# A 4-bit feed-forward stage: rounding sum of the activation one step later, block maxima in PSUM, silu's table loaded ahead

**Trace summary.** How to read it: one execution, slowest core, us unless ns; L and a number is a source line. 1 busy time by engine, 2 the same in 40 slices (tenths; PEclk the granted TensorE clock), 3 DMA queues, 4 the chain that set the end, 5 groups by cost and what they waited for, 6 DMA issues and landing times.

```text
span 622.2 us, 10702 instructions
## 1 busy us (share of the span) xinstructions
PE 410.5 (66%) x3780; PEld 269.7 (43%) x3781; DVE 331.4 (53%) x666; ACT 224.6 (36%) x362; POOL 122.6 (20%) x133
## 2 busy tenths in 40 slices
PE   6281578688878493797788856066567675267765
PEld 6250144345444241464566645033345464145544
DVE  3646855477766342635335466554235453358881
ACT  2264144355544262232122214032431322356642
POOL 1705000000000003000720048500000001335541
PEclk9777577799888797779799966558587786589995
DMA  5013416111114401000123211000000000000000
GB/s 170 2 45 112 152 69 173 64 73 66 65 63 126 178 1 55 1 1 1 46 81 99 81 55 38 8 1 2 1 2 3 2 3 2 1 0 9 17 18 25
DMA packets 25494, 29.72 MB, mean 48 GB/s; under 512 B 2408, under 2 KB 20072, under 8 KB 25200
## 3 DMA queue, kind: packets, MB, share of 16 engines
q1 hardware_dynamic: 24432, 27.11, 13.6%
q0 software_dynamic: 1024, 2.10, 1.1%
HBM read 19.60 MB, written 9.44 MB: 47 GB/s over the span
## 4 chain that ended last, share of the span: by engine, by line
PE 41%; DVE 20%; DMA 15%; issue 8%; ACT 8%; POOL 5%; SPq 2%; DVEq 1%; ACTq 0%; PEldq 0%; POOLq 0%
DMA arena<-arena 13%; PE ps L1157 5%; PE ps L554 4%; PE ps L570 3%; POOL arena L1116 3%; PE ps L1302 3%; PE ps L1494 2%; PE ps L1471 2%; PE ps L539 2%; PE ps L1149 2%; DVE xn L335 2%; PE ps L1485 2%; SPq L420 2%; ACT arena L1563 1%; POOL lnt L324 1%
## 5 line engine op out<-in xcount | busy, mean ns | idle before, releaser
L667 DVE TENSOR_REDUCE arena<-ps 128x2 f32<-128x512 f32 x128 | 82.6, 686 | 49.7 <-PE ps L539 49.0
L780 ACT ACTIVATE arena<-ps 128x1024 f32<-128x1024 f32 x64 | 65.5, 1024 | 89.0 <-PE ps L554 88.7
L554 PE MATMUL ps<-arena 128*128 128x256 bf16 x256 | 43.7, 299 | 36.1 <-DMA arena<-arena 36.1
L539 PE MATMUL ps<-arena 96*128 96x256 bf16 x256 | 47.9, 312 | 16.3 <-DMA arena<-k_parts 10.1
L554 PEld LDWEIGHTS ps<-arena 128*128 128x128 bf16 x256 | 23.2, 103 | 50.7 <-issue 27.3
L570 PE MATMUL ps<-arena 128*32 128x256 f32 x512 | 44.3, 420 | 1.4 <-ACT arena L780 1.0
L539 PEld LDWEIGHTS ps<-arena 96*128 96x128 bf16 x256 | 25.4, 108 | 30.0 <-DVE arena L667 12.2
L1157 PE MATMUL ps<-hT,weights 128*128 128x512 f32 (+1 forms) x64 | 33.8, 667 | 0.0
L1116 POOL DMA_INDIRECT arena<-slot_results,arena x16 | 19.7, 1232 | 53.4 <-DMA slot_results<-arena 48.8
L349 PE MATMUL ps<-ident,xn 128*128 128x128 f32 x32 | 10.5, 446 | 29.8 <-DVE xn L335 29.8
L1665 POOL TENSOR_TENSOR x<-x,arena 128x256 f32<-128x256 f32 x8 | 5.8, 729 | 121.1 <-DVE arena L1633 121.1
(11 more groups left out here) (246 smaller groups left out, 859.8 us busy)
## 6 DMA issues: line engine op xcount, KB each, us to landing
arena<-q_parts SPq DMA_DIRECT2D x16, 288.0 KB
arena<-k_parts SPq DMA_DIRECT2D x48, 96.0 KB
weights<-in_wgu SPq DMA_DIRECT2D x1, 2048.0 KB, 16.2
slots<-zeros SPq DMA_DIRECT2D x8, 256.0 KB, 8.4
arena<-slots SPq DMA_DIRECT2D x16, 128.0 KB, 2.2
slot_results<-arena SPq DMA_DIRECT2D x16, 128.0 KB, 1.8
q_parts<-arena SPq DMA_DIRECT2D x8, 192.0 KB, 2.6
k_parts<-arena SPq DMA_DIRECT2D x8, 192.0 KB, 5.5
```

Of the source, the lines that this page charges most:

```text
L539: mm = pe.matmul(ps_nat[n % 2][:, c * w:(c + 1) * w], stack_q[p][0:KNAT, hd, qt * P:(qt + 1) * P], stack_k[p][0:KNAT, hd, k0:k0 + w], star ...
L554: mm = pe.matmul(ps_t[u % 2][:, c * w:(c + 1) * w], stack_k[p][:, hd, kt * P:(kt + 1) * P], stack_q[p][:, hd, q0:q0 + nq], start=True, sto ...
L667: dve.tensor_reduce(mx[hf][:, qt, w * g:w * (g + 1)], ps_nat[n % 2].rearrange("p (h k) -> p h k", h=w), AX_X, ALU.max).then_inc(s["nat_rea ...
L780: act.activation(prob[u % 2], ps_t[u % 2], ACT.Exp, scale=SCALE).then_inc(s["exp"], 1)
```

**Timings so far.**

| | us |
|---|---|
| time, median of 3 runs (lowest, highest) | 617.85 (616.81, 619.58) |
| the profiled execution's own time | 623.89 |
| span of its profile | 622.2 |
| last stage in it, from the first `normal` (L1874) to the end of the last `add` (L1950) | 535.9 to 619.7 |
| TensorE, VectorE, ScalarE, GpSimd busy over the span | 410.5, 331.4, 224.6, 122.6 |
| mean of one rounding sum `a_sum` (L2004, VectorE) in the last stage | 1.00 |
| last stage's table load on ScalarE (L1903) | 1.28, from 545.48 |
| first `gate_up` (L1827), which the first silu waits for | 544.66 to 549.06 |

**Computes.**

```python
def fp4_quant_dequant(x):              # BLOCK = 16
    xb = x.reshape(shape[:-1] + (shape[-1] // BLOCK, BLOCK))
    scale = jnp.max(jnp.abs(xb), axis=-1, keepdims=True) / 6.0
    scale = jnp.maximum(scale, jnp.float32(1e-12))
    xn = xb / scale
    idx = jnp.searchsorted(_MID, jnp.abs(xn))
    q = _GRID[idx] * jnp.sign(xn) * scale
    return q.reshape(shape)

def fp4_linear(x, w):
    return jnp.einsum('bsk,nk->bsn', fp4_quant_dequant(x), fp4_quant_dequant(w))
...
    gate = fp4_linear(x, w_gate)       # 128 -> 352
    y = fp4_linear(x, w_up)            # 128 -> 352
    h = jax.nn.silu(gate) * y
    return fp4_linear(h, w_down)       # 352 -> 128
...
h = _layernorm(x, axis=-1) * (1 + cb) + sb
x = x + gb * _L1_ffn_ref(h, L1_ffn_w_gate, L1_ffn_w_up, L1_ffn_w_down)
```

**Change tried.** The rounding sum `a_sum(a)` moves from the end of VectorE's step a+2 into step a+3, between the product by the up half and the maxima of that product; for the last pair, in a step without either, it stands behind the `add` of that step. GpSimd's `a_out` follows one step later, ahead of `h_out`. In ScalarE's step silu(s-1) is issued ahead of a_magic(s-2) and no longer behind it. The block maxima `f_max` are one buffer in the PSUM bank of `F_H` in place of four in SBUF. A one-column silu into an unused column of `weights` stands at the head of `act_ffn`.

```diff
--- before.py
+++ after.py
@@ -1685,7 +1685,8 @@
         f_magic = [r.take(PW, BF16) for _ in range(2)]
         h_norm, h_sum = ([r.take(PP) for _ in range(3)] for _ in range(2))
         NBK = (PW + PP) // QB
-        f_max, f_scale, f_inv = ([r.take(NBK) for _ in range(4)] for _ in range(3))
+        f_scale, f_inv = ([r.take(NBK) for _ in range(4)] for _ in range(2))
+        silu_warm = weights[:, 5376:5377]
         f_silu, f_act, f_sq, f_q = ([r.take(PW) for _ in range(2)] for _ in range(4))
         f_norm, f_sum = ([r.take(PW) for _ in range(2)] for _ in range(2))
         aT = [r.take(6 * P).rearrange("p (t f n) -> p t f n", t=2, f=3) for _ in range(2)]
@@ -1780,7 +1781,7 @@
                     diagonal(b + 2)
 
         F_XT, F_QT = ps[:, 0, 0:PP], ps[:, 0, PP:2 * PP]
-        F_H = ps[:, 1, 0:PP]
+        F_H, f_max = ps[:, 1, 0:PP], ps[:, 1, PP:PP + NBK]
         FGU = ps[:, 2:6, :].rearrange("p (t a) n -> p t a n", t=2)
         FB = ps[:, 6:8, :]
         F_Y = FB[:, :, 3 * P:4 * P]
@@ -1919,6 +1920,7 @@
                 rest_ = W1 - 2 * P
                 act.activation(aT[t % 2][0:rest_, :, 2, :], FB[0:rest_, :, 2 * P:3 * P], ACT.Copy).then_inc(f["aT"], 1)
 
+            act.activation(silu_warm, ident[:, 0:1], ACT.Silu)
             act.wait_ge(f["ready"], 2)
             normal(0)
             normal(1)
@@ -1932,10 +1934,10 @@
                     q_T(s - 1)
                 if s < NPAIR:
                     h_magic_(s)
+                if 0 <= s - 1 < NPAIR:
+                    silu(s - 1)
                 if 0 <= s - 2 < NPAIR:
                     a_magic(s - 2)
-                if 0 <= s - 1 < NPAIR:
-                    silu(s - 1)
                 if 0 <= s - 3 < NPAIR:
                     a_T(s - 3)
 
@@ -1948,6 +1950,12 @@
                 dve.wait_ge(f["down"], f["down0"] + t + 1)
                 xt = x[:, 2 * t:2 * t + 2, :]
                 dve.tensor_tensor(xt, F_Y, xt, ALU.add).then_inc(f["added"], 1)
+
+            def a_sum(a):
+                dve.wait_ge(f["a_magic"], a + 1)
+                if a >= 2:
+                    dve.wait_ge(f["aq"], a - 1)
+                dve.tensor_tensor(f_sum[a % 2], f_magic[a % 2], f_norm[a % 2], ALU.subtract).then_inc(f["a_sum"], 1)
 
             dve.wait_ge(ln[3]["root"], ln[3]["root0"] + 1)
             dve.scalar_tensor_tensor(nmr, lnt[:, 1, :], -1.0, lnt[:, 7, :], ALU.mult, ALU.mult).then_inc(f["ready"], 1)
@@ -1961,7 +1969,7 @@
                         dve.wait_ge(f["h_mm"], h + 1)
                         if s >= 4:
                             dve.wait_ge(f["hq"], s - 3)
-                        dve.tensor_reduce(f_max[q][:, HB], blocks_of(F_H), AX_X, ALU.max, apply_absolute_value=True)\
+                        dve.tensor_reduce(f_max[:, HB], blocks_of(F_H), AX_X, ALU.max, apply_absolute_value=True)\
                            .then_inc(f["max"], 1)
                     if with_a:
                         dve.wait_ge(f["silu"], f["silu0"] + a + 1)
@@ -1969,14 +1977,17 @@
                             dve.wait_ge(f["a_norm"], a - 1)
                         dve.tensor_tensor(pairs(f_act[a % 2]), pairs(f_silu[a % 2]), FGU[:, :, 1, 0:W1], ALU.mult)\
                            .then_inc(f["act"], 1)
+                    if 0 <= s - 3 < NPAIR:
+                        a_sum(s - 3)
+                    if with_a:
                         dve.wait_ge(f["act"], f["act0"] + a + 1)
                         if s >= 6:
                             dve.wait_ge(f["aq"], a - 3)
-                        dve.tensor_reduce(f_max[q][:, AB], blocks_of(f_act[a % 2]), AX_X, ALU.max,
+                        dve.tensor_reduce(f_max[:, AB], blocks_of(f_act[a % 2]), AX_X, ALU.max,
                                           apply_absolute_value=True).then_inc(f["max"], 1)
                     done = min(s + 1, NPAIR) + max(0, min(s - 1, NPAIR))
                     dve.wait_ge(f["max"], done)
-                    dve.tensor_scalar(f_scale[q][:, cols], f_max[q][:, cols], 1.0 / 6.0, 1e-12, ALU.mult, ALU.max)\
+                    dve.tensor_scalar(f_scale[q][:, cols], f_max[:, cols], 1.0 / 6.0, 1e-12, ALU.mult, ALU.max)\
                        .then_inc(f["inv"], 1)
                     dve.wait_ge(f["inv"], 2 * s + 1)
                     dve.reciprocal(f_inv[q][:, cols], f_scale[q][:, cols]).then_inc(f["inv"], 1)
@@ -1997,12 +2008,8 @@
                         dve.wait_ge(f["hq"], h - 2)
                     dve.tensor_tensor(h_sum[h % 3], h_magic[h % 2], h_norm[h % 3], ALU.subtract)\
                        .then_inc(f["h_sum"], 1)
-                if with_a:
-                    dve.wait_ge(f["a_magic"], a + 1)
-                    if a >= 2:
-                        dve.wait_ge(f["aq"], a - 1)
-                    dve.tensor_tensor(f_sum[a % 2], f_magic[a % 2], f_norm[a % 2], ALU.subtract)\
-                       .then_inc(f["a_sum"], 1)
+                if not n and 0 <= s - 3 < NPAIR:
+                    a_sum(s - 3)
 
         def pool_ffn(pool):
             f = ffn
@@ -2028,11 +2035,11 @@
                     .then_inc(f["aq"], 1)
 
             pool.memset(f_base, BASE).then_inc(f["ready"], 1)
-            for s in range(NPAIR + 2):
+            for s in range(NPAIR + 3):
+                if s >= 3:
+                    a_out(s - 3)
                 if s < NPAIR:
                     h_out(s)
-                if s >= 2:
-                    a_out(s - 2)
 
         def sp_out(sp):
             with sp.Fori(0, NPAIR) as t:
```

**Outcome.** Run time went up by 2.1%.

| | before | after |
|---|---|---|
| median of all 6 runs, us (lowest, highest) | 618.76 (616.81, 626.68) | 632.82 (627.58, 638.72) |
| span of the profiled execution, us | 622.2 | 632.5 |
| last stage in it, first `normal` to the end of the last `add`, us | 535.9 to 619.7, 83.8 | 529.6 to 630.0, 100.3 |
| starts of the eight `gate_up`, us from the first `normal` | 8.8, 15.5, 22.0, 32.4, 40.4, 48.3, 55.1, 62.4 | 8.8, 16.0, 22.5, 34.7, 45.2, 56.0, 64.1, 72.5 |
| from the start of the last `gate_up` to the end of the last `add`, us | 21.4 | 27.8 |

The changed kernel is slower: the ratio of the times is 1.0209, 95% interval 1.0149 to 1.0268. The ratio leaves out one slow run of each kernel, the highest in the table, which took over 1.5% longer than the fastest of its kernel. Each profile is one execution.

The account below looks back on a forecast made before the run. The prediction took the last stage to set the end, with VectorE's loop and the TensorE-ScalarE loop binding about equally. Rounds 7.7 us plus tail 3.9 gave 11.6 us more, so 629.5 us, 8 times in 10 between 622 and 639.

Parts of the forecast that it names:

- Two loops bind about equally: Last stage: VectorE's step of 7.8 us and the round through TensorE and ScalarE of 7.99 us; the second grows.
- the 7.7 of the sum: Rounds to the gate_ups of pairs 3 to 7: four gain about 1.66 us each, the last about 1.1; 7.7 us.
- The tail grows by 3.9 us: Last pair: a_out, 1.53 + 1.38 us, and the sum, 1.00, now stand ahead of its transposes and down; 3.9 us.
- VectorE's loop is relieved: VectorE's step: sum no longer waits, scale operation of 0.89 us shrinks; off the path if the second loop is longer.
- silu's table load costs nothing: ScalarE, start of the last stage: the load lies within the wait for the first gate_up; nothing added.
- The later sum itself was taken as free: VectorE, last stage: the sum's later place was given a cost in the last pair alone, within the tail's 3.9 us.
- A lower clock widens the range upward: TensorE: more idle time could lower its granted clock in some steps; range widened upward, no time in the sum.
- The term for the rounds: a_magic between silu and the copy, in the rounds to the gate_ups of pairs 3 to 7: 7.7 us.
- the 11.6 us of the sum: Whole kernel: 7.7 us in the rounds plus 3.9 us in the tail, giving 629.5 us.
- The strongest way to the other side: VectorE's loop alone binds, ScalarE's longer queue is absorbed; some 1.1 us saved in six steps, 611 us; chance of faster 0.10.

Follow-up runs that it names:

- both moves: Changed kernel with a_magic put back ahead of silu and the last pair's sum issued ahead of the add of the pair before: 626.40 us, ratio 1.0143.

**Why the prediction was right, and what it left out.**

The main cause is the order of ScalarE's queue: `a_magic` now stands between silu and the copy of `a_T`, in the loop from one `gate_up` to the next. Made alone in the kernel before, this exchange took 634.77 us, a ratio of 1.0292 (1.0212 to 1.0372), as much as the whole change, which went from 618.76 to 632.82 us. Put back alone in the changed kernel, it left 627.64 us and took 7.2 of the 16.5 us by which the last stage had grown. Both figures hold the wait itself, 1.36 us a round, and time that TensorE spent at its lower clock: of the 13.4 us that the exchange alone added to the last stage, some 6.3 are `gate_up` and `down` that ran slower. The last pair's sum behind the `add` costs 3.8 us more. The rest, 5.6 us, comes with the sum's later place, most of it as a lower granted clock. These shares are those of one way to take the change apart; alone in the kernel before, the exchange is worth 13.4 us of the stage and the later sum 5.9.

- **Two loops bind about equally, and the one through TensorE and ScalarE grows.** The mechanism held and the size missed. Shortening VectorE's step by the maxima in PSUM, with the order and the sum as before, left the rounds to pairs 4, 5 and 6 at 7.98, 7.88 and 6.76 us, so the other loop did bind there. The prediction added `a_magic`'s whole 1.66 us to each of four rounds and 1.1 to a fifth. But `down` waited 2.32 us for the copy where it had waited 0.96, and with `gate_up` and `down` at the full clock a round grew by as much: 8.13 us for 6.76 to pair 6, and with the exchange alone 9.23 for 7.88 to pair 5. With the order put back the round to pair 3 shrank by 0.13 us only and that to pair 7 not at all. That the stage still shrank by 7.2 us, close to the 7.7 of the sum, is in part luck: 1.9 us of it are `gate_up` and `down` back at a higher clock.
- **The tail grows by 3.9 us, since the last pair's sum waits for the `add` of the pair before.** This held almost exactly. The last two `add` are 9.81 us apart after the change and 6.01 before it; with the sum ahead of the `add` again they are 6.01 apart, and the stage of the kernel with both moves is 3.75 us shorter than that with ScalarE's order alone. The tail as a whole, from the last `gate_up`, grew by 6.4 us; 2.4 more of that are this `gate_up`, 5.06 us for 2.63.
- **VectorE's loop is relieved, and that brings nothing.** The result is right and the picture is not. The sum was to wait no longer; it still waited 0.70 us for `a_magic` in seven of eight pairs (1.16 to 1.44 us before), as silu now runs ahead of `a_magic`. With ScalarE's order put back it didn't wait at all. The scale operation did shrink from 0.89 to 0.22 us, but VectorE kept the hold: `a_norm` went from 0.88 to a mean of 1.47 us beside GpSimd's multiplication. The Trainium skill says in "SBUF — State Buffer", section "SBUF: two separate sides", that VectorE and GpSimd share a pair of ports as an exclusive lock for a whole instruction, which VectorE's instructions need in a 2-port mode or, against a GpSimd instruction that reads SBUF, with two SBUF inputs. The trace agrees: the scale operation from SBUF took 1.03 us beside GpSimd's multiplication and ended with it, and 0.20 away from it; from PSUM it took 0.22, also beside that multiplication. `a_norm`, with two SBUF inputs, took 1.81 beside it and 0.88 away from it.
- **With the order of before, the same relief shows in the trace.** The maxima in PSUM and the early table load alone, in the kernel before, made the last stage 4.1 us shorter (79.7 us for 83.8), 0.6 us of it by the clock; the times don't settle it (ratio 0.9952, 0.9899 to 1.0004). Beside the later sum the stage was 89.4 us with them and 89.7 without, but the former had 1.2 us more of the lower clock. In the steps of the middle pairs they brought nothing there: the scale operation and `a_norm` took 0.22 and 1.81 us with them, 0.82 and 1.22 without. That silu's table load costs nothing fits the trace: the first silu started 0.04 us behind the end of the first `gate_up` both with the load at its old place and with it ahead. The load was not tried by itself.
- **The later sum itself was taken as free: this step missed.** The prediction gave the later place of the sum a cost in the last pair alone. Alone in the kernel before, with the last pair's sum ahead of its `add`, it cost a ratio of 1.0116 (1.0040 to 1.0193) and 5.9 us of the stage. Some 1.4 us of it stand in the tail, where the sum of pair 6 is now ahead of the maxima of pair 7. Most of the rest is the clock, 3.9 us by the count over `gate_up` and `down`: a `gate_up` at 5.06 us for 2.63 and a `down` at 2.67 for 1.60 are the bulk.
- **A lower clock widens the range upward.** This held, but the sum had it at nothing, and by the count it is the largest single term: `gate_up` and `down` took 13.1 us more than at the full clock in the last stage after the change and 6.1 before, so some 7.0 of the 16.5 us, if all of it lies on the path. The term for the rounds, 7.7 us where 5.3 of the 7.2 that came back are outside the clock, was too high and made up for a part of it. That the 11.6 us of the sum came near the measured 14.1 is so far luck. What sets the lower clock off is open. In all five profiles with the sum one step later the first `down` ran at the lower clock, 2.50 to 2.93 us; in the three without it took 1.60. Each is one execution. TensorE's work ahead of it was much the same: in the kernel before and in that with the later sum alone, it started 28.92 and 28.97 us into the stage, behind a `gate_up` that ran at the lower clock in both. Nor does the idle time just ahead of it sort them: it was 2.32 us in the kernel before with silu first, at the full clock, and 1.98 with the later sum alone, at the lower.

The strongest way to the other side, that ScalarE's longer queue is absorbed and VectorE's saving counts, did not happen: `down` waited 2.32 us for the copy, and 0.96 in the same round before.

**What to carry to other kernels.**

In a pipeline of several engines, moving an operation in one engine's queue is priced by the loop it lands in: look which transfer between engines is issued behind it, and whether it had run in the shadow of another engine until then. Here two operations of 1.66 us, which had cost nothing beside `gate_up`, held the next transfer up by 1.36 us a round. More of TensorE's matmuls ran at the lower clock in every kernel with the longer rounds or the later sum; no run here parts this cost from the wait it came with. An operation moved one step later also has to be followed to the last step, where nothing is left to hide it.

**What the hardware showed that was not expected.**

- A wait between VectorE and GpSimd isn't removed by taking one instruction out of it. The scale operation got 0.67 us faster on average, and `a_norm` behind it became slower by 0.93 us in the five of eight pairs in which GpSimd's multiplication had started first. In the last two pairs the order was the other way about: `a_norm` came first and took 0.90 and 0.89 us, and GpSimd's multiplication took 2.00 us for 1.38.
- The lower clock fell on the same matmul group, the first `down`, in all five profiles with the sum one step later, and in none of the three without it. It started 28.97 to 29.87 us into the stage in the five and 27.60, 28.92 and 30.10 in the three, so its place in time doesn't part them. The price was large beside the waits: 2.4 us for one `gate_up` and 1.1 us for one `down`.
